# Three 4096-wide layers on 8 cores: each layer's product by one level of Strassen's scheme, the residual in DRAM, row statistics gathered at the evictions

## The chip, the cores and the metric

One Trainium2 chip, all 8 NeuronCores, the same program on each with its own 1024 rows of x; the cores do not talk to each other. The metric is device time of the slowest core in microseconds. Before the change the median of three runs is 1461.02 us (1459.83 to 1686.57).

## What is computed

x has 8192 rows of 4096 (float32). Three layers follow each other, each on the layer norm of x:

```python
def _ffn(x, qweight, scales, scaled_zeros, bias):      # int weights 0..15, one scale and zero per 128 inputs
    w = (qweight.astype(jnp.float32) * scales + scaled_zeros).reshape(O, I)
    return jnp.einsum('bsi,oi->bso', x, w) + bias
def _attn(data, mask, weight, bias):                   # a 32x32 block counts if any mask entry in it is > 0
    bm = mask.reshape(Nb, 32, Kb, 32).sum(axis=(1, 3)) > 0
    w = (weight.reshape(Nb, 32, Kb, 32) * bm[:, None, :, None]).reshape(N, K)
    return jnp.einsum('bsk,nk->bsn', data, w) + bias
x = x + 0.5 * _ffn(_layernorm(x), ...)
x = x + _attn(_layernorm(x), ...)
x = x + 0.5 * _ffn(_layernorm(x), ...)
```

All three weights are 4096 x 4096. A core multiplies 1024 x 4096 by 4096 x 4096 three times.

## The kernel before

The residual `R` (1024 rows as 8 row tiles of 128 by 4096, float32) lies in SBUF from start to end, beside `xnT`, the normalized rows, transposed, in bf16. A layer is 8 passes; a pass makes 512 output columns for all 8 row tiles, one PSUM bank each. It walks the 4096 inputs in 16 slabs of 256 (128 x 1024 in bf16, two 128 x 512 halves). For each slab TensorE does 8 tiles x 2 matmuls of 128 x 512 (`slab`, `pair`, L364): 256 matmuls a pass, 6144 in all.

Slabs come through a ring of 8 buffers. GpSimd issues their loads (L302; the load casts 8-bit weights, or float32 attention weights, to bf16), each when TensorE is done with the slab 8 before. VectorE prepares them in place (`prep`): int weights by a multiplication by the scale (L455) and an addition of the zero (L458), attention weights by one multiplication by the block mask (L449). GpSimd also adds the bias to `R` ahead of the eviction (L314; L309 halves it).

At a pass's end VectorE evicts the eight banks into `R` (`add`, L469 or L467). In the next pass it takes that pass's row statistics, one bn_stats per tile (L475). In passes 1 to 6 of layer 0 it also reduces the mask to one entry per block, 64 pieces (L526), with two buffers that ScalarE's queue fills.

At a layer change `change` walks the 8 row tiles: statistics are closed, the tile is normalized in four quarters by ScalarE (L240) and VectorE (L510), TensorE transposes them (L355), and ScalarE (L246) and VectorE (L516) copy them to `xnT`. Meanwhile TensorE runs the last slabs of the old layer in an order written out by hand (`stair`, `TR_AT`) and the first 8 slabs of the new one as tiles come ready (`head`, `AVAIL`). At the start the same happens behind 32 loads of x, all queued at once. In layer 2 each finished tile is stored to `y`. All orders are fixed in the program: each engine has its own list, tied to the others by semaphores.

## Time and profile before

| what | us |
|---|---|
| median of 3 runs | 1461.02 |
| profiled execution, span of the slowest core (core 4) | 1460.2 |
| the other cores of that execution | 1447.4 to 1456.9 |
| TensorE busy / VectorE / GpSimd / ScalarE | 1388.4 / 929.9 / 489.7 / 149.2 |
| DMA: moved, mean rate | 163.48 MB, 112 GB/s |

The profiled execution's own time is given by its span alone, from the first to the last instruction of its slowest core; what lies around it is at most the 0.8 us to the median. Busy times of matmuls overlap, so the number of matmuls and their spacing say more than their busy time. A stretch of the timeline is named by us from the start of the span.

### The profile page before, as it was taken

What the parts mean: (1) busy time and instruction counts of PE and PEld (TensorE: products, weight loads), DVE (VectorE), ACT (ScalarE), POOL (GpSimd) and SP (SyncE); (2) the same over time, 40 slices, a digit from 0 to 9 for tenths busy, and PEclk for the clock granted to TensorE, in tenths of its full rate; (3) what the DMA queues carried; (4) which work ended last, traced back from release to release, by engine and by line L of the source; (5) the groups of instructions that cost most, each with busy time, mean ns of one, the idle gap of its engine ahead of it and who ended that gap; (6) DMA issues with size and microseconds to landing.
All of it is one profiled execution on the core that took longest, in us unless ns stands there. A gap on an engine that the chain in (4) does not pass through costs nothing.

```text
span 1460.2 us, 20171 instructions; the slowest of 8 cores (1447.4 to 1460.2 us)
## 1 busy us (share of the span) xinstructions
PE 1388.4 (95%) x6912; PEld 650.1 (45%) x6912; DVE 929.9 (64%) x1218; ACT 149.2 (10%) x162; POOL 489.7 (34%) x612
## 2 busy tenths in 40 slices
PE   2799999999999977999999999997999999999999
PEld 2444444444444443444444444444444444444444
DVE  6969898898778652544444544557576655656663
ACT  5920000000000371000000000026200000000000
POOL 0053353353344203334233243320433433433431
PEclk9999999999999999999999999999999999999999
DMA  9745455455433305565555555630354353343342
GB/s 295 239 116 145 130 158 145 123 162 143 122 94 91 59 15 91 84 86 74 86 81 78 84 84 79 88 72 16 97 149 134 90 152 123 101 146 121 108 137 80
DMA packets 85635, 163.48 MB, mean 112 GB/s; under 512 B 9632, under 2 KB 10784, under 8 KB 85536
## 3 DMA queue, kind: packets, MB, share of 16 engines
q0 software_dynamic: 57600, 104.88, 33.4%
q1 hardware_dynamic: 14112, 32.15, 7.0%
q10 hardware_dynamic: 13824, 25.17, 5.4%
q8 instruction: 57, 0.93, 0.3%
q14 instruction: 42, 0.34, 0.1%
HBM read 149.45 MB, written 16.91 MB: 114 GB/s over the span
## 4 chain that ended last, share of the span: by engine, by line
PE 91%; DVE 3%; DMA 2%; issue 2%; ACT 1%; SPq 0%; DVEq 0%; ACTq 0%; POOLq 0%
PE ps L364 88%; PE psT L355 2%; DVE stats L475 2%; ACT xnb L240 1%; DMA R<-x_in 1%; DMA ring<-wl 1%; DVE ring L455 0%; SPq L183 0%; DVE istd L495 0%; DVE nmi L497 0%; DVE xnb L510 0%; DVE ring L449 0%; DVE U L510 0%; DVE xnT L516 0%; DVE R L469 0%
## 5 line engine op out<-in xcount | busy, mean ns | idle before, releaser
L364 PE MATMUL ps<-ring,xnT 128*128 128x512 bf16 x6144 | 1346.7, 380 | 7.9 <-DVE ring L449 7.9
L364 PEld LDWEIGHTS ps<-ring,xnT 128*128 128x128 bf16 x6144 | 598.9, 98 | 714.9 <-issue 12.8
L302 POOL DMA_DIRECT2D ring<-ql x256 | 141.0, 551 | 597.5 <-PE ps L364 565.1
L458 DVE TENSOR_TENSOR ring<-ring,U 128x1024 bf16<-128x1024 bf16 x256 | 271.3, 1060 | 27.4 <-DVE ring L455 0.9
L455 DVE TENSOR_TENSOR ring<-ring,U 128x1024 bf16<-128x1024 bf16 x256 | 209.3, 818 | 121.9 <-DMA ring<-ql 121.7
L314 POOL TENSOR_TENSOR R<-R,bias 128x512 f32<-128x512 f32 x192 | 246.7, 1285 | 8.2 <-POOL bias L309 4.3
L449 DVE TENSOR_TENSOR ring<-ring,U 128x1024 bf16<-128x1024 bf16 x128 | 135.3, 1058 | 178.7 <-DMA ring<-wl 178.7
L302 POOL DMA_DIRECT2D ring<-wl x128 | 70.2, 548 | 327.0 <-PE ps L364 321.1
L469 DVE SCALAR_TENSOR_TENSOR R<-ps,R 128x512 f32<-128x512 f32 x128 | 79.3, 682 | 98.0 <-PE ps L364 98.0
L475 DVE BATCH_NORM_STATS2 stats<-R 128x6 f32<-128x512 f32 x192 | 127.6, 684 | 13.4 <-DMA R<-x_in 10.0
L355 PE MATMUL psT<-idn_sb,xnb 128*128 128x128 bf16 x560 | 47.7, 234 | 55.4 <-ACT xnb L240 52.8
L228 ACT ACTIVATE std<-mv,epsc 128x1 f32<-128x1 f32 x24 | 7.2, 298 | 837.2 <-DVE mv L487 837.1
L246 ACT COPY xnT<-psT 128x1024 bf16<-128x1024 bf16 x80 | 79.7, 1005 | 17.8 <-PE psT L355 16.5
L355 PEld LDWEIGHTS psT<-idn_sb,xnb 128*128 128x128 bf16 x560 | 39.1, 105 | 78.5 <-issue 70.7
L467 DVE TENSOR_TENSOR R<-R,ps 128x512 f32<-128x512 f32 x64 | 39.6, 681 | 42.4 <-PE ps L364 42.4
L240 ACT ACTIVATE xnb<-R,nmi,istd 128x1024 bf16<-128x1024 f32 x49 | 58.7, 1234 | 28.7 <-DVE nmi L497 28.6
L526 DVE TENSOR_REDUCE bmraw<-mb 128x2 bf16<-128x512 int32 x64 | 42.9, 670 | 0.6 <-DMA mb<-mask 0.6
L516 DVE COPY xnT<-psT 128x1024 bf16<-128x1024 bf16 x16 | 11.1, 691 | 33.0 <-PE psT L355 33.0
L309 POOL TENSOR_SCALAR bias<-bias 128x512 f32<-128x512 f32 x16 | 24.2, 1512 | 0.5
L355 PE MATMUL psT<-idn_sb,U 128*128 128x128 bf16 x208 | 18.5, 240 | 5.2 <-ACT U L240 4.0
L355 PEld LDWEIGHTS psT<-idn_sb,U 128*128 128x128 bf16 x208 | 15.6, 109 | 12.9 <-issue 9.1
L510 DVE TENSOR_SCALAR U<-R,mv,istd 128x1024 bf16<-128x1024 f32 x19 | 15.4, 810 | 3.0 <-DVE nmi L497 3.0
(14 smaller groups left out, 53.0 us busy)
## 6 DMA issues: line engine op xcount, KB each, us to landing
ring<-ql POOLq DMA_DIRECT2D x256, 256.0 KB, 2.8
ring<-wl POOLq DMA_DIRECT2D x128, 256.0 KB, 4.3
R<-x_in SPq DMA_DIRECT2D x32, 512.0 KB, 20.3
mb<-mask ACTq DMA_DIRECT2D x64, 256.0 KB, 2.8
y<-R SPq DMA_DIRECT2D x32, 256.0 KB, 2.6
y<-R ACTq DMA_DIRECT2D x32, 256.0 KB, 2.8
U<-szl POOLq DMA_DIRECT2D x16, 256.0 KB, 4.4
bias<-fb SPq DMA_DIRECT2D x16, 256.0 KB, 4.6
```

The source lines that it names most:

```text
L240: a.activation(row_buf(layer, t, k)[:], res(t, 1024 * k, 1024), AF.Identity, bias=nmi[:, t:t + 1], scale=istd[:, t:t + 1]).then_inc(aApp, 1)
L246: a.copy(dst, src).then_inc(aXT, 1)
L302: g.dma_start(out=ring[s % RING][:], in_=src[16 * og + s % 16]).then_inc(sW[s % RING], 16)
L314: g.tensor_tensor(dst, dst, bias[:], ALU.add).then_inc(gBias, 1)
L355: ins = t_.transpose(psT[:, 1024 * b + 128 * m:1024 * b + 128 * (m + 1)], row_buf(layer, t, k)[:, 128 * m:128 * (m + 1)], idn_sb[:])
L364: ins = t_.matmul(ps[:, 512 * t:512 * (t + 1)], xnT[:, D * t + 128 * kt:D * t + 128 * (kt + 1)], ring[s % RING][:, 512 * kk:512 * (kk + 1) ...
L449: v.tensor_tensor(w3, w3, bass.AP(U[a // 2], 256 * b + 128 * (a % 2), [[1024, 128], [0, 8], [1, 128]]), ALU.mult).then_inc(vPrep, 1)
L455: v.tensor_tensor(w3, w3, bass.AP(U[og % 2], 0, [[1024, 128], [0, 2], [1, 512]]), ALU.mult).then_inc(vMul, 1)
L458: v.tensor_tensor(w3, w3, bass.AP(U[og % 2], 512, [[1024, 128], [0, 2], [1, 512]]), ALU.add).then_inc(vPrep, 1)
L469: v.scalar_tensor_tensor(dst, src, 0.5, dst, ALU.mult, ALU.add).then_inc(vEv, 1)
L475: v.bn_stats(stats[:, 48 * t + 6 * c:48 * t + 6 * c + 6], res(t, 512 * c, 512)).then_inc(vSt, 1)
L526: v.tensor_reduce(bmraw[:, 2 * m:2 * m + 2], mbuf[m % 2].rearrange("p (a b) -> p a b", b=256), axis=AX.X, op=ALU.max).then_inc(vRed, 1)
```

## The change

A layer is now four passes of 1024 output columns (twelve passes, n = 0 to 11). Pass 0 is a plain product in two halves (`dense`). The other eleven split the rows (A: two halves of four row tiles), the 4096 inputs (two halves) and the 1024 columns (B: two halves of 512) and use Strassen's scheme in Winograd's form. With S1 = A21 + A22, S2 = S1 - A11, S4 = A12 - S2, S3 = A11 - A21 and T1 = B12 - B11, T2 = B22 - T1, T3 = B22 - B12, T4 = B21 - T2 (signs as the code has them), seven products P2 = A12 B21, P1 = A11 B11, P5 = S1 T1, P6 = S2 T2, P3 = S4 B22, P7 = S3 T3, P4 = A22 T4 replace eight, in this order. A product is 8 slabs x 4 tiles x 2 matmuls in four PSUM banks. P6, P7 and P4 go on adding in P1's banks, P3 in P5's; each product is evicted, and each output block takes two evictions, C21 one.

- The T blocks are made slab by slab on VectorE, in place in `wreg` (four regions of 8 slabs) or in `t2` (T2). The S blocks are made once a layer, 16 operations of 128 x 2048, in `blk`, which holds seven blocks of A.
- The residual lives in DRAM (`x_r`, `r1`, `r2`, `y`), as 16 tiles of 128 x 2048 per layer. Each pass loads four into three buffers `rb` and stores them again, on SyncE's queue. VectorE adds the bias (`add_bias`), which GpSimd did.
- The last eviction of each tile also writes its row sum (`accum_out`); ScalarE squares the evicted tile with `accum_out` for the second moment. bn_stats stays for x alone.
- At a layer change rows are normalized in units, half of the rows at a time: h = 0 woven into P7 and P4 of the old layer's last pass, h = 1 into P2 and P1 of the new layer's first. Three of four column groups are loaded back from DRAM for it (`reload`).
- The mask has one buffer; its 64 pieces stand in passes 1 to 5 (`MASK_J`).
- At the start x goes through three buffers instead of straight into `R`.

Cut to its core:

```diff
-NP = 24
-NS = 16 * NP
-RING = 8
+NPASS = 12
+ORDER = ("P2", "P1", "P5", "P6", "P3", "P7", "P4")
+FINAL = {"C11": "P1", "C12": "P3", "C22": "P7", "C21": "P4"}
+HALF = {"C11": (0, 0), "C12": (0, 1), "C21": (1, 0), "C22": (1, 1)}
...
+_odd = dict(P1=(1, 3, 5, 7), P5=(1, 3), P6=(1, 3), P3=(5, 7))
+MASK_J = {1: dict(_odd, P7=(1, 3, 5), P4=(1, 3)), 2: dict(_odd, P7=(1, 3, 5), P4=(1, 3)), 3: _odd,
+          4: dict(P3=(5, 7), P7=(1, 3, 5), P4=(1, 3, 5, 7)),
+          5: dict(P2=(1, 2, 4, 5), P1=(1, 3, 5, 7), P5=(1, 3), P6=(0, 1, 2, 3), P3=(4,))}
...
+    r1 = nc.dram_tensor("r1", [16, 128, 2048], F32, kind="Internal").ap()
+    r2 = nc.dram_tensor("r2", [16, 128, 2048], F32, kind="Internal").ap()
...
+    mbuf = E(nc.sbuf_tensor("mbuf", [128, 512], I32))
...
+        def load_res(n, c):
+            b, u = RB[n][c]
+            stored(s, b, u)
+            s.dma_start(out=rb[b][:], in_=dram_res(res_in[n // 4], c, n % 4)).then_inc(sLd[b], 16)
+        def store_res(n, c):
+            b, u = RB[n][c]
+            finished(s, n, c, 3)
+            s.dma_start(out=dram_res(res_out[n // 4], c, n % 4), in_=rb[b][:]).then_inc(sSt[b], 16)
+        def reload(layer, h, g):
+            slot = BLK[layer - 1][("A12", "A11", "S1")[g]]
+            for nh in range(2):
+                o = 4096 * slot + 2048 * nh
+                s.dma_start(out=blkF[:, o:o + 2048], in_=res_out[layer - 1][(2 * h + nh) * 4 + g]
+                            ).then_inc(sRl[g], 16)
...
+        def square(n, c):
+            h, nh = HALF[c]
+            for q in range(4):
+                finished(a, n, c, q)
+                a.wait_ge(aSq, 16 * n + 4 * (SQ if n else SQ0).index(c) + q)
+                o = 64 * h + 32 + 8 * q + 4 * nh + n % 4
+                a.activation(junk[:], res(n, c, q), AF.Square, bias=cneg[:, 4 * h + q:4 * h + q + 1],
+                             accum_out=acc[:, o:o + 1]).then_inc(aSq, 1)
...
+                while m < MASK_AT.get((n, c), 0):
+                    if m:
+                        a.wait_ge(vRed, m)
+                    p = 16 * MASK_A[m // 16] + m % 16
+                    a.dma_start(out=mbuf[:], in_=mask[:, 512 * p:512 * (p + 1)]).then_inc(sMk, 16)
+                    m += 1
...
+                slab_used(g_, p, "P5", j)
+                prepared(g_, p, "T2", j)
+                load(n, "B21", j)
...
+                if n in (4, 8):
+                    unit_copied(t_, n // 4, 1, 15)
+                else:
+                    taken(t_, n, "P2", q)
+            elif i == "P6":
+                taken(t_, n, "P1", q)
+            elif i == "P3":
+                taken(t_, n, "P5", q)
+            elif i == "P7":
+                taken(t_, n, "P6", q)
+            else:
+                taken(t_, n, "P7", q)
...
+        def product(n, i, weave=None, at=0):
+            for j in range(8):
+                right_wait(n, i, j)
+                left_wait(n, i, j)
+                for q in range(4):
+                    if j == 0:
+                        start_wait(n, i, q)
+                    if weave is not None and at + 4 * j + q in U_AT:
+                        unit(*weave, U_AT[at + 4 * j + q])
+                    ins = pair(n, i, j, q)
+                if j < 7:
+                    ins.then_inc(tS[i], 1)
...
-        def add(p, t):
-            layer, og = p // 8, p % 8
-            v.wait_ge(tTile, 8 * p + t + 1)
-            v.wait_ge(gBias, 8 * p + t + 1)
-            dst, src = res(t, 512 * og, 512), ps[:, 512 * t:512 * (t + 1)]
-            if layer == 1:
-                v.tensor_tensor(dst, dst, src, ALU.add).then_inc(vEv, 1)
-            else:
-                v.scalar_tensor_tensor(dst, src, 0.5, dst, ALU.mult, ALU.add).then_inc(vEv, 1)
-        def pass_stats(p, t):
-            v.wait_ge(vEv, 8 * p + t + 1)
-            chunk_stats(p // 8 + 1, t, p % 8)
+        def deq(n, role, j):
+            kh, nh = QUAD[role]
+            layer, g = n // 4, n % 4
+            w = slab_of(n, role, j)
...
+        def t1(n, j):
+            prepared(v, n, "B11", j)
+            prepared(v, n, "B12", j)
+            slab_used(v, n, "P1", j)
+            v.tensor_tensor(slab_of(n, "B11", j), slab_of(n, "B12", j), slab_of(n, "B11", j), ALU.subtract
+                            ).then_inc(vPr["T1"], 1)
+        def t2t4(n, j):
+            prepared(v, n, "B22", j)
+            prepared(v, n, "T1", j)
+            if j >= 4:
+                slab_used(v, n, "P6", j - 4)
+            elif n in (4, 8):
+                unit_turned(v, n // 4, 1, 12 + j)
+            elif n > 1:
+                slab_used(v, n - 1, "P6", j + 4)
+            else:
+                v.wait_ge(tTr, 32)
+            v.tensor_tensor(t2[j % 4][:], slab_of(n, "B22", j), slab_of(n, "B11", j), ALU.subtract
+                            ).then_inc(vPr["T2"], 1)
+            prepared(v, n, "T2", j)
+            prepared(v, n, "B21", j)
+            slab_used(v, n, "P2", j)
+            v.tensor_tensor(slab_of(n, "B21", j), slab_of(n, "B21", j), t2[j % 4][:], ALU.subtract
+                            ).then_inc(vPr["T4"], 1)
+        def t3(n, j):
+            prepared(v, n, "B22", j)
+            prepared(v, n, "T1", j)
+            v.tensor_tensor(slab_of(n, "B12", j), slab_of(n, "B22", j), slab_of(n, "B12", j), ALU.subtract
+                            ).then_inc(vPr["T3"], 1)
+        def add_bias(n, c):
+            h, nh = HALF[c]
+            loaded(v, n, c)
+            v.wait_ge(sBias[nh], 16 * (n + 1))
+            dst = res(n, c).rearrange("p (q f) -> p q f", q=4)
+            v.scalar_tensor_tensor(dst, bass.AP(bias[nh], 0, [[512, 128], [0, 4], [1, 512]]),
+                                   1.0 if n // 4 == 1 else 0.5, dst, ALU.mult, ALU.add).then_inc(vBias, 1)
+            adds[0] += 1
+        def evict(n, i):
+            c = {"P2": "C11", "P1": "C11", "P5": "C22", "P6": "C12", "P3": "C12", "P7": "C22", "P4": "C21"}[i]
+            h, nh = HALF[c]
+            if i in ("P2", "P5", "P6", "P4"):
+                v.wait_ge(vBias, adds[0])
+            for q in range(4):
+                v.wait_ge(tQ[i], 4 * (n - 1) + q + 1)
+                if i in ("P1", "P3", "P7"):
+                    taken(v, n, {"P1": "P2", "P3": "P6", "P7": "P5"}[i], q)
+                dst = res(n, c, q)
+                o = 64 * h + 8 * q + 4 * nh + n % 4
+                v.scalar_tensor_tensor(dst, bank(bank_set(n, i), q), 1.0 if n // 4 == 1 else 0.5, dst,
+                                       ALU.mult, ALU.add,
+                                       accum_out=acc[:, o:o + 1] if FINAL[c] == i and n < 8 else None
+                                       ).then_inc(vE[i], 1)
...
+                v.tensor_tensor(blk_group(layer, "S1", g), blk_group(layer, "A21", g),
+                                blk_group(layer, "A22", g), ALU.add).then_inc(vS["S1"], 1)
...
+        def mask_piece(n, i, j):
+            if j not in MASK_J.get(n, {}).get(i, ()):
+                return
+            m = seen[0]
+            seen[0] += 1
+            v.wait_ge(sMk, 16 * (m + 1))
...
+            evict(n, "P2")
+            if not first:
+                add_bias(n, "C22")
...
+            for j in range(8):
+                t1(n, j)
+                if n == 1:
+                    deq(n, "B22", j)
+                elif j < 2:
+                    deq(n, "B22", 6 + j)
+                mask_piece(n, "P1", j)
+            evict(n, "P1")
+            if first:
+                for g in (3, 0, 1, 2):
+                    sums(layer, "S2", g)
+                add_bias(n, "C22")
+            for j in range(4):
+                t2t4(n, j)
+                mask_piece(n, "P5", j)
+            evict(n, "P5")
+            for j in range(4):
+                t2t4(n, 4 + j)
+                t3(n, j)
+                mask_piece(n, "P6", j)
+                if first:
+                    sums(layer, "S4", (3, 0, 1, 2)[j])
+            add_bias(n, "C12")
+            evict(n, "P6")
+            for j in range(4, 8):
+                t3(n, j)
+                mask_piece(n, "P3", j)
+                if n == 5 and j == 4:
+                    block_mask(1)
+            if n == 3:
+                block_mask(0)
+            if n == 1 or first:
+                for g in ((3, 0, 1, 2) if first else range(4)):
+                    sums(layer, "S3", g)
+            if more:
+                for j in range(6):
+                    deq(n + 1, "B21", j)
+            evict(n, "P3")
+            if more:
+                deq(n + 1, "B21", 6)
+                deq(n + 1, "B21", 7)
+            if not last:
+                early = 2 if n == 1 or first else 6
+                if more:
+                    for j in range(early):
+                        deq(n + 1, "B11", j)
+                        mask_piece(n, "P7", j)
+                evict(n, "P7")
+                add_bias(n, "C21")
+                if more:
+                    for j in range(early, 8):
+                        deq(n + 1, "B11", j)
+                        mask_piece(n, "P7", j)
+                    for j in range(8):
+                        deq(n + 1, "B12", j)
+                        mask_piece(n, "P4", j)
+            else:
+                deq(n + 1, "B11", 0)
+                deq(n + 1, "B11", 1)
+                moments(nl, 0)
+                deq(n + 1, "B11", 2)
+                scales(nl, 0)
+                for u in range(6):
+                    if u % 2:
+                        row(nl, 0, u)
+                    if u >= 2:
+                        copy_unit(nl, 0, u - 2)
+                    if u < 3:
+                        deq(n + 1, "B11", 3 + u)
+                evict(n, "P7")
+                for u in range(6, 16):
+                    if u % 2:
+                        row(nl, 0, u)
+                    copy_unit(nl, 0, u - 2)
+                    if u in (6, 7):
+                        deq(n + 1, "B11", u)
+                    if u in (9, 10, 11, 12, 13, 14):
+                        deq(n + 1, "B12", u - 9)
+                copy_unit(nl, 0, 14)
+                copy_unit(nl, 0, 15)
+                add_bias(n, "C21")
```

**VectorE, a stretch of a pass in layer 0, before** (numbers left out; R is the residual, mb the mask's buffers, the letters behind "waits" are semaphores: sW and sMk for loads, vMul and vEv for VectorE itself):

```order
L455 TENSOR_TENSOR ring<-ring,U 128x1024 [waits sW0,sSZ0]
L458 TENSOR_TENSOR ring<-ring,U 128x1024 [waits vMul]
L475 BN_STATS stats<-R 128x6 [waits vEv,vAgg]
L526 TENSOR_REDUCE bmraw<-mb 128x2 [waits sMk0]
L455 TENSOR_TENSOR ring<-ring,U 128x1024 [waits sW1,sSZ0]
L458 TENSOR_TENSOR ring<-ring,U 128x1024 [waits vMul]
L475 BN_STATS stats<-R 128x6 [waits vEv,vAgg]
L526 TENSOR_REDUCE bmraw<-mb 128x2 [waits sMk1]
```

**VectorE, beside P1 of pass 2, now** (L770 is T1; tSP1 and tQP1 are TensorE's progress in P1; L822 is the eviction of P1, which also writes a row sum):

```order
L770 TENSOR_TENSOR wreg<-wreg 128x1024 [waits vB11,vB12,tSP1]
L758 TENSOR_TENSOR wreg<-wreg,U 128x1024 [waits sW1_7,sU1]
L762 TENSOR_TENSOR wreg<-wreg,U 128x1024 [waits vMul]
L931 TENSOR_REDUCE bmraw<-mbuf 128x2 [waits sMk]
L770 TENSOR_TENSOR wreg<-wreg 128x1024 [waits vB11,vB12,tSP1] x2
L931 TENSOR_REDUCE bmraw<-mbuf 128x2 [waits sMk]
L770 TENSOR_TENSOR wreg<-wreg 128x1024 [waits vB11,vB12,tSP1] x2
L931 TENSOR_REDUCE bmraw<-mbuf 128x2 [waits sMk]
L770 TENSOR_TENSOR wreg<-wreg 128x1024 [waits vB11,vB12,tSP1]
L770 TENSOR_TENSOR wreg<-wreg 128x1024 [waits vB11,vB12,tQP1]
L931 TENSOR_REDUCE bmraw<-mbuf 128x2 [waits sMk]
L822 SCALAR_TENSOR_TENSOR rb,acc<-ps,rb 128x512 [waits tQP1,vEP2] x4
```

The reductions stood between slabs of three other operations, with two semaphores in turn; now two of T1 stand between them, with one semaphore.

**TensorE, from one pass to the next in layer 0, before** (vPrep: a slab is ready; vEv: the bank is evicted):

```order
L364 MATMUL ps<-ring,xnT 128x512 x15
L364 MATMUL ps<-ring,xnT 128x512 [waits vPrep,vEv]
L364 MATMUL ps<-ring,xnT 128x512
L364 MATMUL ps<-ring,xnT 128x512 [waits vEv]
L364 MATMUL ps<-ring,xnT 128x512
L364 MATMUL ps<-ring,xnT 128x512 [waits vEv]
```

**TensorE, from P7 to P4 in a plain pass, now** (vT3, vT4: a slab of T is ready; vEP7: P7's bank is evicted):

```order
L677 MATMUL ps<-wreg,blk 128x512 [waits vT3]
L677 MATMUL ps<-wreg,blk 128x512 x7
L677 MATMUL ps<-wreg,blk 128x512 [waits vT4,vEP7]
L677 MATMUL ps<-wreg,blk 128x512
L677 MATMUL ps<-wreg,blk 128x512 [waits vEP7]
L677 MATMUL ps<-wreg,blk 128x512
L677 MATMUL ps<-wreg,blk 128x512 [waits vEP7]
L677 MATMUL ps<-wreg,blk 128x512
L677 MATMUL ps<-wreg,blk 128x512 [waits vEP7]
L677 MATMUL ps<-wreg,blk 128x512
```

A slab is 8 matmuls instead of 16, and the four banks of the product just ended are written again by the next one; before there were eight.

## Rows read from the trace of the kernel before

**Rows 1.** The page, busy time and its share of the span, by engine.

```profile
PE 1388.4 (95%) x6912; PEld 650.1 (45%) x6912; DVE 929.9 (64%) x1218; ACT 149.2 (10%) x162; POOL 489.7 (34%) x612
```

**Rows 2.** The chain of waits by line, shares of the span.

```profile
by line: PE ps L364 88.2%; PE psT L355 2.3%; issue 1.9%; DVE stats L475 1.8%; ACT xnb L240 1.3%; DMA R<-x_in 1.1%; DMA ring<-wl 0.8%; DVE ring L455 0.4%; SPq L183 0.3%; DVE istd L495 0.2%; DVE nmi L497 0.2%; DVE xnb L510 0.2%; DVE ring L449
```

**Rows 3.** Timeline of VectorE in the tail: start, us, engine, line, operation.

```profile
1446.73 0.69 DVE L469 SCALAR_TENSOR_TENSOR R<-ps,R 128x512 f32<-128x512 f32 x1 [1.03 <-PE ps L364]
1448.46 0.69 DVE L469 SCALAR_TENSOR_TENSOR R<-ps,R 128x512 f32<-128x512 f32 x1 [1.03 <-PE ps L364]
```

**Rows 4.** Groups by shape: xcount | busy us, mean ns | idle before, releaser.

```profile
L364 PE MATMUL ps<-ring,xnT 128*128 128x512 bf16 x6144 | 1346.7, 380 | 7.9 <-DVE ring L449 7.9
L458 DVE TENSOR_TENSOR ring<-ring,U 128x1024 bf16<-128x1024 bf16 x256 | 271.3, 1060 | 27.4 <-DVE ring L455 0.9
L314 POOL TENSOR_TENSOR R<-R,bias 128x512 f32<-128x512 f32 x192 | 246.7, 1285 | 8.2 <-POOL bias L309 4.3
L455 DVE TENSOR_TENSOR ring<-ring,U 128x1024 bf16<-128x1024 bf16 x256 | 209.3, 818 | 121.9 <-DMA ring<-ql 121.7 <-issue 0.2
L449 DVE TENSOR_TENSOR ring<-ring,U 128x1024 bf16<-128x1024 bf16 x128 | 135.3, 1058 | 178.7 <-DMA ring<-wl 178.7
...
L469 DVE SCALAR_TENSOR_TENSOR R<-ps,R 128x512 f32<-128x512 f32 x128 | 79.3, 682 | 98.0 <-PE ps L364 98.0
...
L240 ACT ACTIVATE xnb<-R,nmi,istd 128x1024 bf16<-128x1024 f32 x49 | 58.7, 1234 | 28.7 <-DVE nmi L497 28.6
...
L526 DVE TENSOR_REDUCE bmraw<-mb 128x2 bf16<-128x512 int32 x64 | 42.9, 670 | 0.6 <-DMA mb<-mask 0.6
...
L516 DVE COPY xnT<-psT 128x1024 bf16<-128x1024 bf16 x16 | 11.1, 691 | 33.0 <-PE psT L355 33.0
...
L497 DVE SCALAR_TENSOR_TENSOR nmi<-mv,istd 128x1 f32<-128x1 f32 x24 | 3.8, 160 | 2.5
```

**Rows 5.** Windows, matmuls L364 alone: window, length, PE, PEld busy, clock, DMA share, GB/s.

```profile
0.00:75.00 75.00, 19.41 (x70) 6.36 (x70) 0.98 0.80 260
...
491.00:568.00 77.00, 47.27 (x189) 17.44 (x190) 0.96 0.30 47
...
972.00:1035.00 63.00, 39.79 (x154) 14.09 (x153) 0.95 0.09 26
```

**Rows 6.** Timeline in pass 1: VectorE, and GpSimd in the same stretch.

```profile
124.12 0.68 DVE L455 TENSOR_TENSOR ring<-ring,U 128x1024 bf16<-128x1024 bf16 x1
124.90 0.69 DVE L458 TENSOR_TENSOR ring<-ring,U 128x1024 bf16<-128x1024 bf16 x1
125.51 0.69 DVE L475 BATCH_NORM_STATS2 stats<-R 128x6 f32<-128x512 f32 x1
...
124.72 0.53 POOL L302 DMA_DIRECT2D ring<-ql  x1 [3.20 <-PE ps L364]
```

**Rows 7.** Timeline, the same beside an addition on GpSimd.

```profile
139.06 1.77 DVE L458 TENSOR_TENSOR ring<-ring,U 128x1024 bf16<-128x1024 bf16 x1
...
138.99 1.28 POOL L314 TENSOR_TENSOR R<-R,bias 128x512 f32<-128x512 f32 x1
```

**Rows 8.** DMA issues by line: KB each, median us from issue to landing.

```profile
mb<-mask ACTq DMA_DIRECT2D x64, 256.0 KB, 2.8
```

**Rows 9.** Windows, all engines; the last two columns are DMA share and GB/s.

```profile
6.00:40.00 34.00, 12.44 (x99) 9.54 (x100) 27.28 (x51) 21.56 (x24) 4.95 (x9) 1.00 1.03 335
...
300.00:480.00 180.00, 180.00 (x836) 81.61 (x834) 148.12 (x181) 0.00 (x0) 75.54 (x89) 1.00 0.41 117
...
620.00:680.00 60.00, 60.00 (x280) 27.20 (x279) 29.48 (x34) 0.00 (x0) 21.64 (x27) 1.00 0.58 80
```

**Rows 10.** Timeline of TensorE in the first change: eight transposes, then matmuls.

```profile
497.23 0.61 PE L355 MATMUL psT<-idn_sb,xnb 128*128 128x128 bf16 x8
...
497.67 1.89 PE L364 MATMUL ps<-ring,xnT 128*128 128x512 bf16 x8
```

**Rows 11.** Waits: us in total, times, longest us.

```profile
DVE ring L449 <- DMA ring<-wl: 178.7, 91, 14.0
```

1122 lines of the change are left out of this document (711 added, 411 removed).

## The prediction

> **What bounds the kernel now.** I read the page's first two parts, then the chain of waits, the groups of instructions, and three stretches of the timeline. TensorE is busy 95% of the span and VectorE 64% [rows 1]; the matmuls of L364 are 88% of the chain [rows 2]. The columns to read there are the count and the chain's share, not "mean ns": matmuls overlap. Their real pace is in the tail, where eight matmuls lie between two evictions 1.73 us apart [rows 3]: 0.216 us each, so 6144 of them [rows 4] are 1327 us. The rest of the span is the start and the two layer changes. The stretch 0 to 75 us holds only 70 of these matmuls; the changes, 77 and 63 us long, hold 189 and 154 [rows 5], that is 41 and 33 us of work, so they cost 36 and 30 us, transposes included. In between no operand is late. VectorE's share is an average with a hidden part: its two-input bf16 operations take 1.06 us in the mean [rows 4], but where GpSimd does no arithmetic they take 0.69 us, also beside GpSimd's issue of a DMA [rows 6], and 1.8 us beside a GpSimd addition [rows 7].
>
> **Matmuls removed.** A column group of 1024 columns was 512 matmuls per layer quarter; the first of the twelve (pass 0) stays so, and each of the other eleven is 7 products of 8 slabs by 4 tiles by 2, 448. Sum 512 + 11 x 448 = 5440, 704 fewer: 152.1 us. The span would be 1308.1 us if nothing else became late.
>
> **What VectorE gets.** GpSimd's arithmetic (192 additions, 16 scalings) goes, so the slowed operations should run at 0.69 us. They start 0.61 us apart, or 0.78 when the next one waits for its result [rows 6], so an int-weight slab of two chained operations is 1.39 us and an attention slab 0.61. Evictions are 0.68 us [rows 4], 0.61 apart by the same overlap. New work per Strassen pass:
> - T1 to T4: 32 operations, of which 8 chained, 20.9 us.
> - Evictions: 28 for 16, 17.1 us.
> - Bias: 4 scalar_tensor_tensor of 2048 f32. The trace has only the 512-column form: twice that is the low end, 1.3, four times 0.68 is the high end, 2.7. I take 2.4, the one-element-per-step case with its fixed part paid once: 9.6 us.
> - Slabs: 32 x 1.39 = 44.5 us (19.5 in layer 1).
>
> A plain pass of an int layer is thus 92.1 us of VectorE beside 7 x 64 x 0.216 = 96.8 us of TensorE. It fits, by 5%, and only if nothing waits. Three places don't fit.
>
> *Passes 1 to 3.* Pass 1 also prepares eight more slabs and the sums S3 (four of 2048 bf16, 1.2 us each): 55.6 + 20.9 + 17.1 + 9.6 + 4.9, and 15 mask pieces of 0.6 [rows 4] make 117 us. Pass 2 is 92.1 + 9 = 101. Pass 3 as far as P3's eviction is 63.5 (8 int slabs, 24 evictions, 3 biases, 10 pieces, 6 attention slabs). Together 281.6 us against 193.6 + 69.1 = 262.7 on TensorE: 19 us over. To this the change adds a wait. The mask had two buffers and now one: ScalarE issues a piece only after VectorE has reduced the last, and a landing takes 2.8 us [rows 8]. In P1 of passes 2 and 3 only two T1 operations (1.2 us) stand between pieces, as the order of VectorE ahead of this text shows. So VectorE stands about 1.8 us three times there, once in P3, and some 2 us in P5, where the first load is queued behind ScalarE's squares: 9 us in passes 2 and 3, 3 in pass 1, 21 in all. Behind the waiting reduction stand T1, the evictions and T2, and TensorE waits for T1 and T2. VectorE starts the stretch with 3 us in hand: 19 + 21 - 3 = 37. The final evictions also write a row sum, 56 of them up to there. The trace has no such form: the low end is nothing, the high end one more tiny operation, 0.16 us [rows 4]. I take half: 5 us. This step costs 42 us (10 to 60).
>
> The trace shows evictions of 0.68 us without a sum [rows 4]. The Trainium skill, "VectorE: DVE Perf Modes", section "Two Vector instructions with no wait between them", says that an operation that also writes its accumulator is two instructions, the main one and a read of the accumulator. This speaks against the change; by it the whole 9 us of the high end would be paid, and the sum would be 4 us more.
>
> *The start.* x came in 32 loads all queued at once; now a tile waits for one of three buffers, freed by the application of the tile three before. A tile is 2.1 MB, 6.3 us at 335 GB/s [rows 9], and VectorE has some 8 us of work per tile (eight in 0 to 75 us), so it just fits. 0 to 20 us; I take 5, near the row.
>
> *Change to layer 1 (passes 3 and 4).* The 256 transposes are as before: eight take 0.44 us [rows 10], 14 us. ScalarE's 24 half rows per half, 0.6 to 0.7 us each by half of 1.24 [rows 4], keep pace with the 16 units; the statistics come some 3 and 4 us late in the two halves, 7 us. Then the transfers. In layer 1 one slab per 3.46 us (16 matmuls) keeps the DMA engines 0.58 busy [rows 9]: 2.0 us a slab, 64 us for 32. A residual tile of 1.05 MB at 335 GB/s is 3.1 us, eight a pass 25. The 12 reloads are 38. Two passes need 2 x 89 + 38 = 216 us of DMA in 208 us of TensorE, and most of it falls from P5 on, when slabs come free. VectorE takes four slabs of B22 before it scales the second half, in order; behind them stand the rows, and TensorE's transposes. I take 20 us (0 to 60). The change costs 14 + 7 + 20 = 41 for 36: +5.
>
> *Change to layer 2 (passes 7 and 8).* Int slabs are lighter, 1.4 us by the share 0.41 [rows 9], so no DMA term. But VectorE in pass 7 after P7 has 8 slabs (11.1), 12 copies of 0.69 [rows 4], 5 half rows and 4 evictions, 24 us beside P4's 19 with its transposes, and the statistics come after two more int slabs: 7 us. Pass 8 has 128 us of VectorE (16 sums of 1.2, 34 slabs, copies, rows, the rest as above) beside 104: it stalls ahead of P5, P6 and P4, 18 us in all. So 14 + 25 = 39 for 30: +9.
>
> *P4's start.* P7's banks are read and at once written by P4, as the order of TensorE ahead shows; before, the work of eight tiles stood between. With VectorE at hand four evictions cost nothing, since TensorE needs 1.7 us until it returns to a bank. In passes 8 to 10 it comes 1 to 2 us late: 4 us.
>
> *At no cost.* Residual loads and stores in plain passes have at least one product (13.8 us) between free buffer and use; ScalarE's squares (4 x 0.7 us a tile) fill an idle engine; if VectorE is the late one, they hide too. The end is the same: last product tile by tile.
>
> **Sum.** 1308.1 + 42 + 5 + 5 + 9 + 4 = 1373 us. The profiled span is 1460.2, 0.8 under the median of 1461.02, which I leave aside.
>
> **Rivals.**
> A. VectorE keeps up. The walk above counts evictions and mask waits one after the other; if they fall into TensorE's own gaps, the layer 0 term is 10, the changes lose most of their stalls and fall to 22 and 20 us, under the 36 and 30 of before, and the time is 1308 + 10 + 5 - 14 - 10 + 4, about 1303. For it: the plain pass fits. Against it: the 19 us over need no wait at all.
> B. The DMA engines bound layer 1 and both changes. At 89 us a pass the load is 0.92 of the time. If tiles move no faster than weight slabs do (0.52 MB of f32 read per 2.0 us, 262 GB/s), eight are 32 us and a pass 96; with bursts after each product perhaps 10 us late in each of four passes, and 20 more at the change: 1373 + 60 = 1433. For it: VectorE's longest wait for an attention slab, 14.0 us [rows 11], shows that a burst is not hidden. The share 1.03 at 335 GB/s in 6 to 40 us [rows 9] is the most this trace moves. The Trainium skill, "HBM Reference", section "Specifications (TRN2)", gives an effective 358 GB/s per core. In pass 3 and its reloads 37.8 MB would be 106 us by the page and 113 by the row, so by the page the term of 20 is some 7 less.
> C. Slower. VectorE's operations stay at their means because GpSimd's additions are not what slows them: a slab stays 0.82 + 1.06 = 1.88 us and T operations 1.06. Pass 2 is then 28.7 us longer; five int passes and the T part of pass 3 add 157, pass 0 about 12: 1542 us. It decides slower from 0.17 us per operation over 528 of them, a mean of 0.86. Against it: 0.69 us without GpSimd's arithmetic, with a DMA share of 0.4 to 0.6 in those stages [rows 6, 9].
>
> **Numbers.** Forecast case 0.58, A 0.18, B 0.18, C 0.06. The forecast's own range is 1345 to 1400. With A's 1303 mostly inside and B's middle, 1310 to 1435 leaves 0.08 below and 0.12 above. A measurement of this kernel tells about 2% from no change, 1432 to 1490. Faster: 0.58 + 0.18 + 0.10 of B = 0.86; within 2%: 0.08 of B, with hardly any of C; slower: 0.06.
>
> **What would show it.** Right: 5440 matmuls still 0.216 us apart; VectorE's two-input operations at 0.69 and its busy share over 80%; waits of TensorE for VectorE of some 40 us before the first change, few in passes 5 and 6, more in pass 8; waits of the mask reductions for the mask DMA near 20 us; weight-slab waits in pass 4. Wrong: T operations over 0.8 us, bias operations under 1.5 or over 3, matmuls that run at a lower granted clock for long, or TensorE waiting through layer 1 for slabs (B).

## The result, and the profile after

The kernel is slower: 1528.8 us in the median of four runs (1520.86 to 1532.4), against 1461.28 for the kernel before; the ratio is 1.0453, with a 95% interval of 1.0419 to 1.0488. The prediction said 1373 us, 1310 to 1435, and faster with a chance of 0.86: its sign and its range are both wrong. The profiled execution took 1526.96 us, its slowest core (core 5) 1525.4, the others 1499.9 to 1521.0. In some executions of every kernel the cores of one die, or of both, show a lower granted clock and take longer (the kernel before once took 1740.37 us, with 0.82 on one die); all ratios here leave such executions out, while a median in us may contain one.

The page after, busy time and the granted clock by fortieths of the span, then the chain of waits by line, against [rows 1, 2]:

```profile
PE 1286.3 (84%) x6208; PEld 589.8 (39%) x6208; DVE 1144.2 (75%) x1835; ACT 237.7 (16%) x422; POOL 217.8 (14%) x413
...
PEclk9899988998989888998888999999989999999999
...
PE ps L677 35%; DMA mbuf<-mask 14%; PE ps L594 6%; DVE wreg L758 4%; DVE rb L822 3%; DVE rb L807 2%; PE psT L694 2%; DVE bmraw L931 2%; DVE stats L946 2%; DMA wreg<-wl 1%; DVE wreg L797 1%; DVE t L785 1%; DMA rb<-r 1%; ACT junk L417 1%; DMA blkF<-r 1%
```

TensorE was busy 95% of the span, now 84%. Matmuls were 88% of the chain; now the landing of the mask alone is 14% of it. The clock is at 8 tenths in 12 of the first 22 fortieths, and in one after them.

Groups by shape (xcount | busy us, mean ns | idle before, and what ended it), against [rows 4]:

```profile
L677 PE MATMUL ps<-wreg,blk 128*128 128x512 bf16 x4224 | 958.1, 387 | 90.5 <-DVE rb L822 49.1 <-DVE wreg L770 40.0 <-DVE blk L865 1.1
L762 DVE TENSOR_TENSOR wreg<-wreg,U 128x1024 bf16<-128x1024 bf16 x256 | 177.3, 692 | 26.8
L758 DVE TENSOR_TENSOR wreg<-wreg,U 128x1024 bf16<-128x1024 bf16 x256 | 175.3, 685 | 0.2
L677 PE MATMUL ps<-t,blk 128*128 128x512 bf16 x704 | 170.2, 401 | 62.1 <-DVE t L785 62.1
L594 PE MATMUL ps<-wreg,blk 128*128 128x512 bf16 x512 | 117.7, 387 | 0.0
L807 DVE SCALAR_TENSOR_TENSOR rb<-bias,rb 128x2048 f32<-128x2048 f32 x48 | 109.5, 2284 | 24.5 <-DMA rb<-x_r 15.9 <-DMA rb<-r 5.3 <-DMA bias<-ab 2.5
...
L770 DVE TENSOR_TENSOR wreg<-wreg 128x1024 bf16<-128x1024 bf16 x88 | 56.6, 684 | 0.0
L931 DVE TENSOR_REDUCE bmraw<-mbuf 128x2 bf16<-128x512 int32 x64 | 43.8, 684 | 133.0 <-DMA mbuf<-mask 132.9
...
L822 DVE DVE_READ_ACCUMULATOR rb<-ps,rb 128x1 f32 x112 | 9.3, 83 | 0.0
```

Read the counts first: 4224 + 704 + 512 = 5440 matmuls, as predicted. Then VectorE's prices: 0.685 and 0.692 us for the slab operations that took 0.82 and 1.06 before, 0.684 for T1. Then the last column. TensorE waits 62.1 us for T2 (L785), 49.1 for evictions and 40.0 for T1 (L770), 151 in all, and VectorE itself waits 132.9 us for the mask.

Windows, one for each of passes 1 to 11 (us; busy time of each engine with its count; granted clock, DMA share, GB/s):

```profile
177.00:313.00 136.00, 106.65 (x449) 45.19 (x448) 98.72 (x160) 15.24 (x38) 17.97 (x34) 0.90 0.62 166
313.00:447.00 134.00, 104.83 (x448) 44.50 (x447) 105.12 (x173) 13.03 (x32) 17.95 (x34) 0.90 0.58 167
447.00:593.00 146.00, 112.94 (x577) 53.37 (x576) 96.27 (x169) 30.68 (x57) 22.17 (x41) 0.89 0.75 173
593.00:729.00 136.00, 109.75 (x579) 51.63 (x578) 98.07 (x156) 31.23 (x57) 16.90 (x32) 0.94 0.78 188
729.00:880.00 151.00, 106.13 (x448) 45.03 (x447) 85.57 (x146) 13.04 (x32) 16.90 (x32) 0.86 0.67 144
880.00:977.00 97.00, 96.96 (x450) 43.55 (x448) 64.09 (x108) 13.04 (x32) 16.90 (x32) 1.00 0.82 169
977.00:1096.00 119.00, 109.44 (x578) 52.82 (x577) 94.48 (x166) 30.69 (x57) 17.96 (x35) 0.96 0.77 218
1096.00:1231.00 135.00, 110.63 (x579) 51.73 (x578) 117.81 (x173) 21.45 (x33) 17.95 (x35) 0.94 0.60 188
1231.00:1328.00 97.00, 96.99 (x450) 43.57 (x448) 90.88 (x135) 0.00 (x0) 17.97 (x34) 1.00 0.60 186
1328.00:1425.00 97.00, 96.99 (x449) 43.63 (x448) 87.31 (x129) 0.00 (x0) 17.96 (x34) 1.00 0.60 184
1425.00:1522.00 97.00, 97.00 (x450) 43.82 (x448) 61.87 (x89) 0.00 (x0) 0.53 (x1) 1.00 0.25 91
```

This view places the loss. Passes 6 and 9 to 11 take 97 us, at full clock, which is their 448 matmuls at 0.216 (96.8). The mask is reduced in passes 1 to 5, and each of those is 37 to 55 us over 96.8, at a clock of 0.86 to 0.94 (passes 3 and 4 also hold the transposes of the layer change). Pass 5 stands out: VectorE has only 86 us of work in 151.

By the starts of the first matmuls, what each stretch takes over 96.8 us a pass, beside what the prediction's terms allow it (transposes and change stalls included):

| passes | measured over 96.8 each | predicted |
|---|---|---|
| 1 to 4 | 165 | 42 + 41 = 83 |
| 5 | 54.5 | 0 |
| 7 and 8 | 60 | 39 |
| 6, 9, 10, 11 | 1 | 4 |

That is 281 for 126, 155 us too little, and the median is 1528.8 - 1373 = 156 over the forecast. What is left is small: 1308.1 - 66 (the changes of before) + 281 = 1523, and the span is 1525.4, so the start cost some 2 us, for the 5 predicted.

Waits of VectorE in passes 1 to 5, one pass after the other (us in total, times, longest):

```profile
DVE bmraw L931 <- DMA mbuf<-mask: 16.2, 6, 4.4
DVE rb L807 <- DMA rb<-x_r: 15.9, 1, 15.9
...
DVE bmraw L931 <- DMA mbuf<-mask: 22.8, 10, 4.3
...
DVE bmraw L931 <- DMA mbuf<-mask: 27.7, 8, 10.0
...
DVE bmraw L931 <- DMA mbuf<-mask: 16.4, 3, 9.7
...
DVE bmraw L931 <- DMA mbuf<-mask: 51.9, 17, 9.9
DVE wreg L753 <- DMA U<-bm_d: 13.0, 1, 13.0
```

The prediction had 21 us of mask waits in passes 1 to 3 and none later; the trace has 67 there and 68 in passes 4 and 5 (together 2 more than the 132.9 of the whole span, as a wait at the edge of two passes stands in both).

One of them with what stands behind it, VectorE in pass 3 (start, us, engine, line, operation, idle before), then ScalarE's issue of that piece, SyncE's queue, and TensorE:

```profile
492.75 0.69 DVE L931 TENSOR_REDUCE bmraw<-mbuf 128x2 bf16<-128x512 int32 x1 [1.62 <-DMA mbuf<-mask]
493.35 0.68 DVE L822 SCALAR_TENSOR_TENSOR rb<-ps,rb 128x512 f32<-128x512 f32 x1
493.95 0.08 DVE L822 DVE_READ_ACCUMULATOR rb<-ps,rb 128x1 f32 x1
493.95 0.69 DVE L822 SCALAR_TENSOR_TENSOR rb<-ps,rb 128x512 f32<-128x512 f32 x1
...
495.79 0.69 DVE L785 TENSOR_TENSOR t<-wreg 128x1024 bf16<-128x1024 bf16 x1
496.72 0.69 DVE L790 TENSOR_TENSOR wreg<-wreg,t 128x1024 bf16<-128x1024 bf16 x1 [0.24 <-DVE t L785]
...
498.25 0.69 DVE L790 TENSOR_TENSOR wreg<-wreg,t 128x1024 bf16<-128x1024 bf16 x1 [0.24 <-DVE t L785]
508.99 0.69 DVE L931 TENSOR_REDUCE bmraw<-mbuf 128x2 bf16<-128x512 int32 x1 [10.04 <-DMA mbuf<-mask]
509.59 0.68 DVE L785 TENSOR_TENSOR t<-wreg 128x1024 bf16<-128x1024 bf16 x1
```

```profile
497.01 0.36 ACTq L460 DMA_DIRECT2D mbuf<-mask  x1
```

```profile
495.95 0.32 SPq L299 DMA_DIRECT2D r<-rb  x1
497.04 1.66 SPq L305 DMA_DIRECT2D blkF<-r  x2
```

```profile
496.80 3.62 PE L677 MATMUL ps<-t,blk 128*128 128x512 bf16 x16
510.42 4.96 PE L677 MATMUL ps<-t,blk 128*128 128x512 bf16 x16 [10.00 <-DVE t L785]
```

Read them as one story. The last reduction, at 492.75, frees the buffer. ScalarE is then squaring an evicted tile and issues the next piece only at 497.01. A 1.05 MB store has gone out at 495.95 and two 1.05 MB reloads follow from 497.04; the piece of 0.26 MB lands 12 us after its issue. The T2 of the next slab stands behind the reduction, and TensorE stands 10 us. After that 16 matmuls take 4.96 us where 16 took 3.62: the granted clock is 0.75 in 497 to 509 us and 0.74 in 509 to 517, so part of these 16 went by at 1.2 GHz instead of 2.4. TensorE pays for the wait twice.

### The profile page after: what moved, and what is told of

It reads as the page before. It is cut to its first block, busy times and chain, and to the rows that moved or that the text cites. A ratio compares the mean times of both kernels' runs of the same rounds, so it can differ in the third digit from the quotient of the medians.

```text
span 1525.4 us, 21124 instructions; the slowest of 8 cores (1499.9 to 1525.4 us)
## 1 busy us (share of the span) xinstructions
PE 1286.3 (84%) x6208; PEld 589.8 (39%) x6208; DVE 1144.2 (75%) x1835; ACT 237.7 (16%) x422; POOL 217.8 (14%) x413
## 4 chain that ended last, share of the span: by engine, by line
PE 44%; DMA 21%; DVE 21%; issue 11%; ACT 1%; DVEq 1%; ACTq 0%; SPq 0%; POOL 0%; POOLq 0%
PE ps L677 35%; DMA mbuf<-mask 14%; PE ps L594 6%; DVE wreg L758 4%; DVE rb L822 3%; DVE rb L807 2%; PE psT L694 2%; DVE bmraw L931 2%; DVE stats L946 2%; DMA wreg<-wl 1%; DVE wreg L797 1%; DVE t L785 1%; DMA rb<-r 1%; ACT junk L417 1%; DMA blkF<-r 1%
## 5 line engine op out<-in xcount | busy, mean ns | idle before, releaser
L677 PE MATMUL ps<-wreg,blk 128*128 128x512 bf16 x4224 | 958.1, 387 | 90.5 <-DVE rb L822 49.1
L677 PEld LDWEIGHTS ps<-wreg,blk 128*128 128x128 bf16 x4224 | 414.9, 99 | 601.2 <-issue 141.3
L504 POOL DMA_DIRECT2D wreg<-ql x256 | 136.2, 535 | 720.1 <-DVE t L785 296.7
L822 DVE SCALAR_TENSOR_TENSOR rb<-ps,rb 128x512 f32<-128x512 f32 x308 | 192.4, 683 | 55.5 <-PE ps L677 53.1
L677 PE MATMUL ps<-t,blk 128*128 128x512 bf16 x704 | 170.2, 401 | 62.1 <-DVE t L785 62.1
L417 ACT ACTIVATE junk<-rb,cneg 128x512 bf16<-128x512 f32 x128 | 92.4, 722 | 830.4 <-DVE rb L822 702.1
L762 DVE TENSOR_TENSOR wreg<-wreg,U 128x1024 bf16<-128x1024 bf16 x256 | 177.3, 692 | 26.8
L758 DVE TENSOR_TENSOR wreg<-wreg,U 128x1024 bf16<-128x1024 bf16 x256 | 175.3, 685 | 0.2
L931 DVE TENSOR_REDUCE bmraw<-mbuf 128x2 bf16<-128x512 int32 x64 | 43.8, 684 | 133.0 <-DMA mbuf<-mask 132.9
L677 PEld LDWEIGHTS ps<-t,blk 128*128 128x128 bf16 x704 | 70.0, 102 | 161.4 <-issue 92.8
L807 DVE SCALAR_TENSOR_TENSOR rb<-bias,rb 128x2048 f32<-128x2048 f32 x48 | 109.5, 2284 | 24.5 <-DMA rb<-x_r 15.9
L753 DVE TENSOR_TENSOR wreg<-wreg,U 128x1024 bf16<-128x1024 bf16 x128 | 81.7, 684 | 50.7 <-DMA wreg<-wl 28.1
L594 PE MATMUL ps<-wreg,blk 128*128 128x512 bf16 x512 | 117.7, 387 | 0.0
L694 PE MATMUL psT<-idn_sb,t 128*128 128x128 bf16 x512 | 43.3, 233 | 44.0 <-ACT t L422 34.9
L594 PEld LDWEIGHTS ps<-wreg,blk 128*128 128x128 bf16 x512 | 49.9, 99 | 55.9 <-issue 1.1
L785 DVE TENSOR_TENSOR t<-wreg 128x1024 bf16<-128x1024 bf16 x88 | 60.2, 684 | 1.9 <-PE ps L677 1.9
L584 PE MATMUL psT<-idn_sb,t 128*128 128x128 bf16 x256 | 26.3, 264 | 39.1 <-ACT t L402 35.4
```

Source lines behind the costliest of these rows:

```text
L417: a.activation(junk[:], res(n, c, q), AF.Square, bias=cneg[:, 4 * h + q:4 * h + q + 1], accum_out=acc[:, o:o + 1]).then_inc(aSq, 1)
L504: g_.dma_start(out=slab_of(n, role, j), in_=src[16 * (4 * nh + n % 4) + 8 * kh + j]).then_inc(sW[r][j], 16)
L594: ins = t_.matmul(ps[:, 512 * t:512 * (t + 1)], blk_tile(0, name, t % 4, 2 * j + kk), w[:, 512 * kk:512 * (kk + 1)], start=(s == 0 and kk ...
L677: ins = t_.matmul(bank(bank_set(n, i), q), blk_tile(n // 4, name, q, 2 * j + kk), w[:, 512 * kk:512 * (kk + 1)], start=(i in ("P2", "P1", ...
L694: ins = t_.transpose(psT[:, 1024 * b + 128 * m:1024 * b + 128 * (m + 1)], t2[u % 4][:, 128 * m:128 * (m + 1)], idn_sb[:])
L753: v.tensor_tensor(w3, w3, bass.AP(U[nh], 256 * (2 * kh + j // 4) + 128 * (g // 2), [[1024, 128], [0, 8], [1, 128]]), ALU.mult).then_inc(vP ...
```

## Experiments

M is the theory that the mask's wait is the cause: one buffer, an in-order VectorE with TensorE's operands behind it, and the clock after each stop. Its rivals are named with each run. Every kernel is compared with the kernel before on the same chip.

**e1_one_load.** Only the first mask piece is loaded, 63 loads are left out, and all 64 reductions read it (so the mask in use is wrong from the second piece on).

```diff
-                while m < MASK_AT.get((n, c), 0):
-                    if m:
-                        a.wait_ge(vRed, m)
+                while m < min(MASK_AT.get((n, c), 0), 1):
...
-            v.wait_ge(sMk, 16 * (m + 1))
+            v.wait_ge(sMk, 16)
```

> The mask's first piece is loaded once and reduced 64 times; 63 of 64 mask loads are left out (so the block mask is not the reference's), all of VectorE's work stays. Theory M (the single mask buffer: every reduction waits for a load that starts only after the one before, VectorE stands, TensorE stands behind it and its clock falls): passes 1 to 5, 132 to 151 us long in the changed kernel, fall to what VectorE's work needs, some 100 to 125 us each; time 1350 to 1395 us, granted clock 0.97 or more. Rival V (VectorE's work itself is what passes 1 to 5 lack time for, the waits only fill its gaps): the time falls by at most 40 us, to 1485 or more. Rival P (the lower granted clock of 0.94 comes from the denser work, not from waits): clock stays at 0.94 to 0.95 and the time stays over 1430.

Measured 1414.11 us (1409.86 to 1427.68), ratio 0.9676 (0.9628 to 0.9725). The clock of its cores is 0.967 to 0.973 (after: 0.933 to 0.951). Passes 1 to 5 take 589.5 us for 703.8, so all of the 115 us comes from where the mask is; pass 5 alone falls from 151.3 to 115.0. So the loads cost 115 us where the prediction allowed 21: 94 of the 156 us by which it was off, and enough for the sign. V (at most 40 us) and P (a clock of 0.94 to 0.95) fell. The time expected was 20 to 60 us lower: other waits remain, which the next runs take up. The run takes away the loads' bytes together with the waits; f1 tells the two apart.

**e2_piece_ahead.** The piece is issued ahead of the squares instead of behind them, with the same single buffer.

```diff
-                while m < MASK_AT.get((n, c), 0):
+                while m < min(MASK_AT.get((n, c), -1) + 1, 64):
```

> One buffer as before, but ScalarE issues the next group's first mask load as soon as the buffer is free, ahead of its squares, not behind them. Theory M with the queueing behind the squares as the larger part: of the 133 us of mask waits some 50 go, those at the first piece of a group (P5, P7, P4, next P1), and the time falls to 1450 to 1480. If the length of a landing is the larger part: the waits between pieces of one group stay, and the time falls by less than 40 us.

Measured 1507.49 us in the one execution that can be compared, so there is no interval. In it the waits for the mask are 112.7 us, 34 times, for 132.9; over the eight cores they are 103.5 to 112.7, for 117.9 to 132.9. The place in ScalarE's queue is a small part of the wait, some 20 us; the larger one is the landing itself.

**h2_before_one_buffer.** The kernel before, with one mask buffer instead of two.

```diff
...
-                a.wait_ge(vRed, m - 1)
-            a.dma_start(out=mbuf[m % 2][:], in_=mask[:, 512 * m:512 * (m + 1)]
-                        ).then_inc(sMk[m % 2], 16)
+                a.wait_ge(vRed, m)
+            a.dma_start(out=mbuf[0][:], in_=mask[:, 512 * m:512 * (m + 1)]
+                        ).then_inc(sMk[0], 16)
...
```

> The kernel before with one mask buffer instead of two, nothing else: the change's extra wait put where VectorE has time. Theory: each of the 64 pieces waits some 0.5 to 2 us (2.0 us of other work between two pieces against a landing of 2.8), 50 to 120 us of VectorE's idle time in all, and as slabs are ready ahead of TensorE the time stays within 1% of 1461. Rival (a wait in VectorE's queue costs TensorE time in this kernel as well): 1500 or more.

Measured 1470.8 us, ratio 1.0061 (1.0041 to 1.0081). Its group of reductions, with the wait:

```profile
L526 DVE TENSOR_REDUCE bmraw<-mb 128x2 bf16<-128x512 int32 x64 | 43.7, 683 | 68.5 <-DMA mb<-mask 68.4
```

VectorE waits 68.4 us where it waited 0.6 [rows 4], and that costs 9 us. A buffer fewer is not dear in itself: with VectorE at 62% and TensorE's slabs eight deep ahead, 68 us of waiting are nearly free, while 133 us cost 115 in the changed kernel. The longest here is 4.5 us, there 10.0, so the two cases differ in the length of the waits as well as in what stands behind them. The changed kernel with its second mask buffer back was not run.

**k1_short_loads.** In passes 1 to 11 only 256 of the 2048 columns of a residual tile are loaded (the rest of the tile is what the buffer held); stores and reloads stay whole.

```diff
-            s.dma_start(out=rb[b][:], in_=dram_res(res_in[n // 4], c, n % 4)).then_inc(sLd[b], 16)
+            w = 256 if n else 2048
+            s.dma_start(out=rb[b][:, 0:w], in_=dram_res(res_in[n // 4], c, n % 4)[:, 0:w]).then_inc(sLd[b], 16)
```

> The changed kernel, but in passes 1 to 11 only the first 256 of the 2048 columns of each residual tile are loaded from DRAM (0.13 MB instead of 1.05 MB; the stores and the reloads at the changes stay whole, and so does every other instruction). Seven eighths of the residual loads' bytes are gone. It asks whether the mask pieces land late (3.4 us in the median, up to 10 and more) because residual tiles are on the DMA engines at the time. Theory Q (the residual's traffic lengthens the landings): the waits for the mask fall from 132.9 to 75 to 105 us, the wait of 15.9 us for the first tile of pass 1 halves, and the time falls by 25 to 55 us, ratio to the kernel before 1.007 to 1.028. Rival (the landings are long by the mask's own load and by the int-weight and slab loads, or what costs is that a piece is issued only after the last is reduced): mask waits 120 us or more, the time falls by less than 15 us, ratio 1.035 or more.

Measured 1505.67 us, ratio 1.0287 (1.0239 to 1.0335), by the ratios 24 us less. The mask waits are 98.7 to 111.5 us over the eight cores, mean 104, for 117.9 to 132.9, mean 126. That is at the edge of what Q said (25 us, a ratio of 1.028) and well clear of the rival; the wait for the first tile, 10.3 us on the slowest core, did not halve. So 23 us of waiting and 24 us of time come from the residual's loads. The mask piece lands after 3.1 us in the median, for 3.4. What the stores and reloads add was not taken apart. Together with e1 this says that most of the cost would be there with short loads too.

**e4_short_rows.** Each residual transfer is cut into four of 512 columns, so that its rows are 2 KB instead of 8.

```diff
-            s.dma_start(out=rb[b][:], in_=dram_res(res_in[n // 4], c, n % 4)).then_inc(sLd[b], 16)
+            for q in range(4):
+                s.dma_start(out=rb[b][:, 512 * q:512 * (q + 1)],
+                            in_=dram_res(res_in[n // 4], c, n % 4)[:, 512 * q:512 * (q + 1)]).then_inc(sLd[b], 16)
...
```

> All residual transfers (load, store, reload) cut into four of 512 columns each, 2 KB rows instead of 8 KB, same bytes. Theory Q (a mask piece or weight slab of 2 KB rows waits its turn behind the 8 KB rows of residual transfers on the same engines): median landing of mask loads falls from 3.4 to about 3 us and the waits of 9 to 10 us go to 5 or 6; mask waits fall from 133 to 90 us, time to 1480 to 1500. Rival (the bytes in front decide, not the rows' length): landings and time stay within 1%.

Measured 1535.98 us, ratio 1.051 (1.0485 to 1.0535), mask waits 128.2 us. Long rows ahead of the mask's short ones are not the cause; that theory fell.

**g1_bias_later.** The bias of C11 in pass 1 is added behind the last slabs of B12 instead of first.

```diff
-                add_bias(n, "C11")
+                if n > 1:
+                    add_bias(n, "C11")
...
+                if n == 1:
+                    add_bias(n, "C11")
```

> The changed kernel with one order changed: in pass 1 the bias addition to C11 behind the eight slabs of B12. Theory: VectorE's 15.9 us wait for that residual tile (stored by pass 0, then loaded into the same buffer) shrinks to some 5 us, the gap of TensorE between P1 and P5 of pass 1 (10.7 us) goes, and the time falls by about 10 us to 1517. Rival (the mask waits behind it take the gain up): within 4 us of 1527.

Measured 1522.17 us, ratio 1.0417 (1.0393 to 1.0441), 6.6 us less, but the interval overlaps that of the changed kernel (1.0419 to 1.0488), so the size is uncertain. The wait for the tile falls from 15.9 us to 6.9 and pass 1 from 136.2 us to 124.8. The prediction listed the residual loads of plain passes under "At no cost" and had no term for this one, of the first Strassen pass. Its buffer is stored only at 177.60 us, when pass 1 has begun, and the load goes out at 185.59.

**e5_one_load_early_mask.** e1, and the first half of the block mask is closed ahead of P1's eviction in pass 3 instead of behind P3, and GpSimd stores it before the scales of pass 4 are loaded. Its way through DRAM starts some two products earlier.

```diff
...
+            if n == 3:
+                block_mask(0)
             evict(n, "P1")
...
-            if n == 3:
-                block_mask(0)
...
```

> As the run with one mask load (63 loads left out), and the first half of the block mask goes to DRAM and back during P5 of pass 3 instead of in front of the first attention slab. Theory: the one wait of 9.6 us of VectorE for the block mask in pass 3 goes, and as VectorE is the late engine there, 8 to 10 us of the time with it, against the run with one mask load. Rival: it is hidden or turns into a wait for weight slabs: within 3 us of that run.

Measured 1403.6 us, ratio 0.9604 (0.9581 to 0.9627), 10 us less than e1. Pass 3 falls from 115.8 us to 108.6. So some 10 us of e1's time are the round trip of the block mask's first half through DRAM, closed too late in pass 3; no mask piece has to land in either run. The second half was left where it was: VectorE waits for it in pass 5, 18.3 us in e1's profiled execution (10.3 to 18.3 over its cores) and 13.0 us in the changed kernel, and with no piece to land pass 5 still takes 115.0 us in e1 and 111.8 here.

**f1_mask_on_act.** The whole computation. ScalarE, which issues the mask's loads anyway, now waits for them and sums them: two activations of 256 entries with a row sum for each piece, in passes 0 to 4. VectorE has no mask pieces.

```diff
...
+                    a.wait_ge(sMk, 16 * (m + 1))
+                    for k in range(2):
+                        if m or k:
+                            a.wait_ge(aMk, 2 * m + k)
+                        a.activation(mjunk[:], mbuf[:, 256 * k:256 * (k + 1)], AF.Identity,
+                                     accum_out=bmraw[:, 2 * p + k:2 * p + k + 1]).then_inc(aMk, 1)
...
```

> The whole computation, with all 64 mask loads. The mask's blocks are reduced on ScalarE (two activations of 256 with a row sum per piece, spread over passes 0 to 4), still with one buffer. VectorE has neither the 64 reductions nor their waits. Theory M: passes 1, 2, 3 and 5 fall to what the run with one load had, less the reductions of 0.6 us: about 118, 100, 110 and 105 us; time 1385 to 1410 us, faster than the kernel before by 4 to 5%. Rival (the mask's 16 MB of transfers, not VectorE's wait for them, made passes 1 to 5 long, by delaying slabs and residual tiles): the time stays over 1440.

Measured 1421.71 us, ratio 0.9724 (0.9704 to 0.9743). Its longest wait:

```profile
ACT mjunk L467 <- DMA mbuf<-mask: 351.8, 64, 14.1
```

The waits for the mask are longer than ever, 352 us, and the kernel is 107 us faster: on ScalarE little stands behind them. All bytes still move, and the time is within 8 us of e1, where no piece had to land. VectorE also lost the 64 reductions, some 39 us of work at 0.61 each. Even if all of that had been time of the kernel, some 68 of the 107 us are left for the waits, with every byte still moving, now in passes 0 to 4; and e1, which kept the reductions, gained as much. So it was VectorE's waits that counted.

**f2_mask_on_act_early.** f1 with g1 and both halves of the block mask earlier: the first as in e5, the second in pass 5 behind P2's eviction instead of among P3's slabs.

> As the run with the mask on ScalarE, and three orders changed: both halves of the block mask are made one or two products earlier, and in pass 1 the bias addition to C11 stands behind the eight slabs of B12, not ahead of them. Theory: the waits for the block mask (9.6 and 13 us in the changed kernel) and the 15.9 us wait for the residual tile in pass 1 go, each on VectorE as the late engine: another 20 to 35 us, time 1355 to 1385. Rival (they hide in each other or turn into waits for slabs): within 10 us of the other run.

Measured 1411.21 us, ratio 0.9642 (0.9619 to 0.9665), some 10 us less than f1 where 20 to 35 were expected: nearer to the rival. In pass 3 the statistics now wait, since ScalarE's squares stand behind mask pieces (core 1):

```profile
494.76 0.22 DVE L885 TENSOR_REDUCE red<-acc 128x8 f32<-128x64 f32 x1 [22.68 <-ACT junk L419]
```

**f3_mask_spread.** f2 with the pieces laid where ScalarE has nothing else: fewer in pass 0, none ahead of the change in pass 3, 20 in pass 4 for 14.

```diff
...
+MASK_N = {(0, "C11"): 6, (0, "C12"): 6,
+          (1, "C11"): 4, (1, "C12"): 7, (1, "C22"): 2, (1, "C21"): 1,
+          (2, "C11"): 4, (2, "C12"): 7, (2, "C22"): 2, (2, "C21"): 1,
+          (3, "C11"): 4,
+          (4, "C11"): 3, (4, "C12"): 9, (4, "C22"): 3, (4, "C21"): 5}
...
```

> As the run with the mask on ScalarE and the early block mask, but with fewer mask pieces ahead of squares that somebody waits for: 6 for 10 in the second half of pass 0, none for 4 in P5 to P3 of pass 3, the rest later. There the squares waited behind mask loads (5.5 us a piece on ScalarE): the residual load of pass 1 went out at 203 us for 186, and the moments of the first change waited 20 us. Theory: pass 1 falls from 119 to 122 us to about 106, pass 3 from 135 to about 108, time 1365 to 1380 us, 6 to 7% under the kernel before, clock 0.975 or more. Rival (ScalarE's queue is not what the two waits hang on): 1400 or more.

Measured 1397.35 us (1395.29 to 1399.76), ratio 0.9561 (0.9545 to 0.9577). Passes 1 and 3 came as expected, 104.0 and 108.3 us; the total did not, since pass 5 takes 129.7: VectorE closes the block mask's second half there and waits for the last piece, as its line of the waits says:

```profile
DVE bmres L942 <- ACT mjunk L467: 24.6, 1, 24.6
```

**f4_second_half_later.** f3 with that closing behind P5's eviction; ScalarE's store and reload of this half stand behind the squares of C12 instead of C11.

```diff
...
-            if n == 5:
-                block_mask(1)
...
             evict(n, "P5")
+            if n == 5:
+                block_mask(1)
```

> The whole computation, as f3_mask_spread, with one thing moved: in pass 5 VectorE turns the second half of the block sums into the block mask after P5's eviction instead of after P2's, and ScalarE stores and reloads it behind the squares of C12 instead of C11. In f3_mask_spread VectorE waited 24.6 us there for the last mask piece and TensorE stood 30.4 us between P1 and P5 of pass 5 (129.7 us long). Theory M (the mask's way through one buffer is what costs, wherever an engine that works in order stands behind it): the wait goes, since ScalarE has a further 40 us for the same pieces; pass 5 takes 98 to 108 us, the others stay as in f3_mask_spread, total 1366 to 1378, ratio to the kernel before 0.935 to 0.943. Rival: ScalarE's store and reload of the block mask now come too late for pass 6's slabs of B21, and a wait of 10 to 25 us appears at the end of pass 5 or in pass 6: total 1385 to 1397.

Measured 1383.22 us (1374.5 to 1406.23), ratio 0.9444 (0.9393 to 0.9496), better than both kernels. By the ratio that is 1380 us, 2 over the range that was expected. The rival is wrong as well: TensorE has no wait of over 2.2 us at the end of pass 5 or in pass 6. But pass 5 still takes 116.5 us. On core 3, windows from late in pass 4 to the gap in pass 5, then two lines of VectorE's timeline and SyncE's issues (pass 5 starts at 615.9 us):

```profile
590.00:606.00 16.00, 15.96 (x74) 6.83 (x73) 10.30 (x24) 1.02 (x4) 4.76 (x9) 1.00 1.02 197
606.00:622.00 16.00, 16.00 (x76) 7.25 (x75) 10.55 (x22) 2.51 (x9) 3.70 (x7) 1.00 1.05 173
622.00:640.00 18.00, 18.00 (x85) 8.20 (x84) 1.46 (x1) 3.69 (x12) 0.00 (x0) 1.00 0.99 200
```

```profile
638.54 2.29 DVE L813 SCALAR_TENSOR_TENSOR rb<-bias,rb 128x2048 f32<-128x2048 f32 x1 [19.28 <-DMA bias<-ab]
...
657.93 2.29 DVE L813 SCALAR_TENSOR_TENSOR rb<-bias,rb 128x2048 f32<-128x2048 f32 x1 [11.10 <-DMA rb<-r]
```

```profile
592.70 0.32 SPq L301 DMA_DIRECT2D r<-rb  x1
625.08 0.32 SPq L296 DMA_DIRECT2D rb<-r  x1
```

The DMA share is about 1 for 50 us, and the bias and the residual tile land late. A full set of DMA engines alone does not explain it. e1, which loads no further mask piece, has a share of 1.03 to 1.04 over the same 50 us, and there VectorE waits at most 1.9 us for a bias on any core, and for no residual tile. Its windows and SyncE's issues (core 3; pass 5 starts at 650.7 us):

```profile
641.00:657.00 16.00, 16.00 (x75) 7.23 (x74) 14.59 (x28) 2.29 (x6) 3.69 (x7) 1.00 1.03 212
657.00:675.00 18.00, 18.00 (x85) 8.21 (x84) 7.73 (x11) 0.96 (x4) 0.00 (x0) 1.00 1.04 239
```

```profile
628.55 0.32 SPq L299 DMA_DIRECT2D r<-rb  x1
636.64 0.32 SPq L294 DMA_DIRECT2D rb<-r  x1
```

What differs is when the loads go out. The tile C12 is stored 22 to 23 us ahead of pass 5 in both. The next residual tile, into the same buffer, and the biases behind it follow after 8 us in e1 and after 32 us in f4, because SyncE also waits for ScalarE's squares of C12, and in f4 these stand behind nine mask pieces. ScalarE waits 11 us each for the last two of those while the DMA share is over 1:

```profile
620.41 0.42 ACT L467 ACTIVATE mjunk<-mbuf 128x256 bf16<-128x256 int32 x1 [10.98 <-DMA mbuf<-mask]
```

So it is the mechanism of M once more, one engine further on, with the full DMA engines lengthening the landings. This is read from two traces; no run took it apart.

## Why the prediction was wrong

**Right.** The count (5440) and the pace (a product of 64 matmuls takes 13.8 us where nothing waits). VectorE's price of 0.69 us without GpSimd's arithmetic, so rival C fell. The bias operation, 2.28 us for 2.4, and evictions 0.61 apart. A plain pass fits: 97.1 us in int and in attention layers alike. So the saving of 152 us is real, and the time came back elsewhere. (VectorE's share is 75% and not over 80, as the span grew.) Rival B fell as a bound of the changed kernel: pass 6, with a DMA share of 0.82, runs at full pace. Rival A needed VectorE in time, and it was not.

**The step that failed: the mask term of "Passes 1 to 3".** It said 21 us of waits; it was 132.9 over passes 1 to 5, and e1 prices it at 115 us of time, in which the slower clock behind each stop is contained. With 94 us less, 1435, the kernel would have been faster than before and at the upper end of the range. Three things went into the miss.

- The landing. I took 2.8 us, the median of [rows 8]. The median of after is 3.4, but what counts with one buffer is the slow landing, up to 12 us, and with 43 waits a median says nothing of it. The residual's loads are 23 us of the waits (k1), the place behind the squares some 20 (e2). The rest I can't give to one stream.
- The place. I walked VectorE through passes 1 to 3 because it is over-full there, and took its slack in layer 1 as cover. The waits of 16.4 and 51.9 us in passes 4 and 5 were not in the sum at all. VectorE's slack doesn't help there: the order is fixed, T1 and T2 stand between the reductions, and TensorE consumes a slab every 1.73 us. Pass 5 has the most slack and the largest loss.
- The clock. The prediction named a lower granted clock among the signs of being wrong, and gave it no term. The mean went from about 1.00 in plain passes to 0.86 to 0.94 in passes 1 to 5, and over the span the slowest core had 0.940; in e1, with the waits gone, 0.967.

**Other terms.** In pass 1 the first residual tile costs some 6.6 us by g1; the sum had no term for it. The block mask's round trip was not in the sum: its first half costs 10 us by e5, and behind its second half, in pass 5, e1 is still 18 us over 96.8, with a wait of 18.3 us; that was not tested alone. Passes 7 and 8 cost 60 us together (22 and 38) for 39, transposes included; no experiment took these apart. P4's start cost 0.3 us in passes 9 and 10 and not 1 to 2. The accumulator's 5 us were not paid: 112 reads of 0.083 us lie beside the next eviction, which starts 0.61 us after the last (493.35, 493.95 above). The Trainium skill, "VectorE: DVE Perf Modes", section "Two Vector instructions with no wait between them", says that such an operation is two instructions; the trace agrees, each has its own row. But the second adds nothing to the spacing in this trace, so the 4 us that I weighed by it would have been wrong too.

**Size against sign.** Without the mask's 115 us the kernel has 1414 us, without the first tile and the block mask's first half as well about 1397 (that sum was not run). That is inside the range, but the forecast without its own 21 us for the mask would be 1352, so 45 us of other misses remain: 21 in passes 7 and 8, some 18 in pass 5. Of the single causes only the mask's is large enough to decide the sign.

## What to carry to other kernels

A buffer taken away is priced by what stands behind the waiting instruction, not by the wait alone: 68 us of it cost 9 in one order and 133 cost 115 in another, while 352 us on an engine with little behind them left the kernel within 8 of the run without loads (with 39 us less work on VectorE). Price it with the slowest landing while other bursts are on the DMA engines, in every pass where it occurs, and above all where the waiting engine seems to have time. Before a wait is moved to an engine that seems free, look at what stands behind it in that engine's queue, and at the DMA share there: in f4 the squares, and behind them the next loads, stood behind pieces that took up to 11 us to land.

## What the runs showed of the hardware

- TensorE's stops cost more than their length. Passes without stops hold a granted clock of 1.00; pass 5, with 45 us of stops, has 0.86, and after a stop of 10.00 us 16 matmuls took 4.96 us for 3.62.
- Two-input bf16 operations of 128 x 1024 on VectorE took 0.684 to 0.692 us in every group once GpSimd did no arithmetic, beside 256 + 128 DMA issues on GpSimd's queue.
- A chained pair (T2, then T4 that reads it) starts 0.93 us apart (495.79 and 496.72), of which 0.24 is the wait for its result; the pair of [rows 6] took 0.78.
- The DMA share reached 1.05 at only 173 GB/s where the mask, attention slabs and the residual mixed; without the mask, in e1, 1.03 went with 212; in the start of the kernel before 1.03 went with 335 GB/s [rows 9]. The rate alone did not tell that the engines were full.
